# A four-sample transformer decoder layer on eight cores: samples 2 and 3 begin inside the last FFN stages, in the memory of the raw weights

## The chip, the cores and the metric

The kernel runs on one Trainium2 chip, on all 8 NeuronCores, each with its own four samples of the batch of 32. The metric is the device time in microseconds of the slowest core. TensorE (PE in the profile) multiplies into eight PSUM banks; VectorE (DVE), ScalarE (ACT) and GpSimd (POOL) do the rest; SyncE (SP) issues all transfers.

## The reference

Each sample is x (256 tokens x 256 channels) with a context of 77 x 256. All in float32:

```python
x = x + attn(layernorm(x), Wqkv, bqkv, Wout, bout)        # 16 heads of 16; rope on q and k; softmax over 256 keys
x = x + xattn(layernorm(x), ctx, Wq, Wk, Wv, Wo, ...)     # 16 heads, softmax over 77 keys
x = x + ffn(layernorm(x))
# ffn: nodes -1..5; for c in 0..5, with earlier nodes a, b, d:
#   q, k, v = ew[c,:] * (nodes[a|b|d] @ We[e] + be[e]);  nodes[c] = act_w[c] * mha_8heads(q, k, v) + q
#   out = layernorm(nodes[5], ln_g, ln_b)
```

So a sample is a chain of eight attention stages, here called SELF (0), CROSS (1) and the six FFN stages 2 to 7.

## The kernel before

Every sample goes through its eight stages in order; two samples are in work at a time, each with its own set of buffers (a slot: samples 0 and 2 use slot 0, samples 1 and 3 slot 1). The weights stay in SBUF for all four samples. While samples 0 and 1 are in their first stages, the kernel also fuses pairs of FFN weights (We times Wq, Wk or Wv), from units that arrive by DMA in four places of memory (`node_t`).

What runs when is written out by hand, or rather by a planner, in one string `ORDER` of 1,777 steps. `PLAN` is its list, and every engine walks it and issues the steps that are its own, in this order; semaphore waits do the rest. A step is named by kind, sample, stage and part: `S2.0.3` is the fourth group of scores of sample 2 in SELF, and `@62` are the PSUM banks that it takes. The kinds:

- `LOADX`, `LOADC`, `LW`, `LT`, `LU`, `STORE`: transfers of x, context, weights, tables, FFN units, output, all on SP's one queue.
- `LNS`, `LNP`, `LNN` (DVE, POOL, DVE): layer norm in three steps; `TR`/`TRE` (PE/ACT): its transpose and the copy to `h_t`. `TR0.0@1+16` has 16 products of the identity matrix with itself ahead of it, which compute nothing.
- `Q`/`QB`, `K`, `V` (PE): projections. In SELF the queries then go through rope: `QI` (ACT) copies them out with the bias, `QX` (DVE) shuffles the halves, `QC` and `QS` (POOL) multiply by cosine and sine, `QA` (DVE) adds; `KI`, `KX`, `KC`, `KS`, `KA` do the same for the keys, and `KH` (ACT) deals them to heads.
- `S` (PE): scores, for their maxima only; `SM` (ACT) copies half of them, `MX` (DVE) takes the maxima, `NM` (POOL) splits them, `MT` (PE) and `MR` (ACT) turn them into rows. `ST` (PE): scores again, less the maxima; `EX` (ACT): exponent; `PV` (PE): times the values. `CM`, `CG`, `RC`, `NR`: merging and normalizing; `PA`, `PS`: row sums in FFN stages; `OA`, `OB` (PE): output products; `XB` (POOL) and `XA` (DVE): bias and residual; `WP0`, `WP1` (DVE): weights of SELF and CROSS dealt by heads out of `w_qkv` and `w_x` into `w_qk` and `w_xqk`; `RB`, `FU`, `FB`, `BT`, `NB` (PE): set-up products; `FA`, `FC`, `FN` (DVE): last norm.

The first steps of a sample share memory with other work of their slot: the normed x lies in `n_tok`, which is also the place of the rope's input, of the tile sums `PA` of FFN stages and of the merged sums; the rope's products lie in `pair_sums` and `v_full`. Hence the queries' and the keys' rope follow one another (`KI` waits for `QC` and `QX`, `KX` and `KC` for `QA`), and a later sample's layer norm waits until the last stage of the sample before it in the slot has made its sums:

```python
elif k == "LNN":
    if j == SELF and b >= SLOTS:
        ... dve.wait_ge(sem["sums_ready"], count)   # ("PS", b - SLOTS, LAST, last_group(LAST))
```

All four inputs pass through one buffer `x_next`, so `LOADX1` waits for `XB0.0`, and that for `RB0`, whose weights come by DMA. `KH` of sample 2 waits for the last `ST` of sample 0, since `k_heads` is one per slot. In the order, S2.0.0 stands behind all of stage 7 of sample 1 but its output product.

Of the kernel before, what the change touches and what calls it, by code (L numbers as in the profile page):

```python
# [228 lines left out]
LOADX0 LW0 LT0 LW2 LW3 LT1 LNS0.0 CL0 LNP0.0 WP0 LNN0.0 SG0 TR0.0@1+16 RB0@6 TRE0.0 Q0.0@1 RE0 XB0.0 QB0.0 K0.0@2 QI0.0 LOADX1  # L229
LW1 QX0.0 QC0.0 QS0.0 KI0.0 LU0 RB1@7 LOADC1 QA0.0 V0.0@5 LU1 WP1 LOADC0 KC0.0 LU3 LU2 KX0.0 WS0 K1.1@0 KS0.0 VE0.0 WS1  # L230
K0.1@1 KA0.0 LNS1.0 KH0.0 LU5 LW6 RE1 LNP1.0 KI0.1 S0.0.0@42 KI1.1 LU4 LNN1.0 SM0.0.0 MX0.0.0.0 TR1.0@7 TRE1.0 S0.0.1@02
MX0.0.0.1 WS3 Q1.0@7 MX0.0.1.0 SM0.0.1 NM0.0.0 LU7 QB1.0 WS5 MX0.0.1.1 S0.0.2@02 QI1.0 LU9 NM0.0.1 K1.0@6 SM0.0.2
MX0.0.2.0 QC1.0 WS2 QX1.0 XB1.0 MT0.0.0@2 LU6 MX0.0.2.1 S0.0.3@04 KI1.0 LW5 QS1.0 MR0.0.0 MX0.0.3.0 SM0.0.3 LOADX2
ST0.0.0@62 QA1.0 ST0.0.1@40 EX0.0.0.1 MX0.0.3.1 KC1.0 EX0.0.0.0 FU7@2 KX1.0 NM0.0.2 WS9 NM0.0.3 KS1.0 PV0.0.0@3
EX0.0.1.0 FE7 LU13 FU4@6 KA1.0 EX0.0.1.1 KH1.0 MT0.0.1@1 PV0.0.1 FE4 MR0.0.1 ST0.0.2@04 CM0.0.0 CG0.0.0 FB0@2 EX0.0.2.0
LU11 BR0 EX0.0.2.1 LU8 S1.0.0@60 ST0.0.3@42 SM1.0.0 MX1.0.0.0 PV0.0.2@0 EX0.0.3.0 MX1.0.0.1 EX0.0.3.1 S1.0.1@64 NM1.0.0
PV0.0.3 SM1.0.1 MX1.0.1.0 V1.0@2 CM0.0.1 MX1.0.1.1 RC0.0.0 CG0.0.1 NM1.0.1 S1.0.2@64 VE1.0 NR0.0.0 S1.0.3@20 SM1.0.2
RC0.0.1 MX1.0.2.1 MT1.0.0@4 FU8@5 MR1.0.0 WS6 NR0.0.1 OB0.0.0@4 SM1.0.3 LU10 MX1.0.2.0 OB0.0.1 KH0.1 MX1.0.3.0 NM1.0.2
ST1.0.0@06 FE8 FU13@2 EX1.0.0.0 XA0.0 LNS0.1 EX1.0.0.1 ST1.0.1@04 MX1.0.3.1 LNP0.1 LNN0.1 PV1.0.0@3 EX1.0.1.0 NM1.0.3
FE13 FB2@6 EX1.0.1.1 XB0.1 MT1.0.1@1 LU17 BR2 TR0.1@2 LW4 PV1.0.1 TRE0.1 Q0.1@6 CM1.0.0 QB0.1 MR1.0.1 CG1.0.0 ST1.0.2@04  # L240
QH0.1.1 RC1.0.0 FU17@2 QH0.1.0 EX1.0.2.1 EX1.0.2.0 S0.1.2@46 FE17 MX0.1.2.1 ST1.0.3@02 MX0.1.2.0 PV1.0.2@6 EX1.0.3.0 SC5
NM0.1.2 V0.1@7 NR1.0.0 EX1.0.3.1 S0.1.0@04 PV1.0.3 MX0.1.0.1 FU11@3 MX0.1.0.0 CM1.0.1 NM0.1.0 VE0.1 CG1.0.1 KH1.1
MT0.1.0@7 MT0.1.1@1 FB1@2 MR0.1.0 FE11 RC1.0.1 ST0.1.0@64 LU12 BR1 LU15 OB1.0.0@3 MR0.1.1 EX0.1.0.0 NR1.0.1 EX0.1.0.1
ST0.1.1@06 PV0.1.0@5 EX0.1.1.0 OB1.0.1 EX0.1.1.1 WS12 PV0.1.1 XA1.0 ST0.1.2@60 LNS1.1 CM0.1.0 FU10@3 EX0.1.2.0 CG0.1.0
LNP1.1 EX0.1.2.1 ST0.1.3@06 LNN1.1 LU14 RC0.1.0 LU16 PV0.1.2@2 SC2 XB1.1 LOADC2 EX0.1.3.0 LNS2.0 TR1.1@5 EX0.1.3.1
V1.1@4 TRE1.1 FE10 PV0.1.3 Q1.1@5 CM0.1.1 QB1.1 CG0.1.1 FU15@0 QH1.1.0 NR0.1.0 RC0.1.1 VE1.1 NR0.1.1 S1.1.0@26 QH1.1.1
OB0.1.0@5 MX1.1.0.1 OB0.1.1 MX1.1.0.0 FU16@1 XA0.1 NM1.1.0 LNS0.2 S1.1.2@24 FE16 LNP0.2 FU14@6 MX1.1.2.1 LNN0.2
MX1.1.2.0 MT1.1.0@1 TR0.2@7 MR1.1.0 FE15 NM1.1.2 ST1.1.0@24 TRE0.2 XS0 SC3 MT1.1.1@1 EX1.1.0.1 OA0.2@7 EX1.1.0.0 MR1.1.1
FE14 ST1.1.1@02 SC0 EE0.2.1 EE0.2.0 PV1.1.0@6 EX1.1.1.0 FB3@7 EX1.1.1.1 Q0.2@1 PV1.1.1 ST1.1.2@24 CM1.1.0 QB0.2
EX1.1.2.1 CG1.1.0 K0.2@0 QH0.2.1 EX1.1.2.0 BR3 RC1.1.0 QH0.2.0 ST1.1.3@46 NR1.1.0 KH0.2 BT0@1 EX1.1.3.0 PV1.1.2@0  # L250
S0.2.0@42 EX1.1.3.1 PV1.1.3 MX0.2.0.0 V0.2@6 CM1.1.1 BE0 SM0.2.0 CG1.1.1 BT1@1 K0.3@7 MX0.2.0.1 RC1.1.1 NR1.1.1 NM0.2.0
OB1.1.0@0 KH0.3 FB4@5 VE0.2 MT0.2.0@7 OB1.1.1 BR4 MR0.2.0 S0.2.1@62 XA1.1 BE1 LNS1.2 ST0.2.0@40 SM0.2.1 MX0.2.1.0 LNP1.2
K0.4@2 EX0.2.0.1 LNN1.2 EX0.2.0.0 MX0.2.1.1 TR1.2@6 PV0.2.0@0 TRE1.2 PA0.2.0.1 NM0.2.1 PA0.2.0.0 OA1.2@3 LNP2.0
# [1497 lines left out]
```

## Time and profile before

| | |
|---|---|
| median of 3 runs | 619.51 us (618.65 to 620.31) |
| profiled execution | 620.83 us, span 619.0 us on the slowest core (core 7); cores 612.6 to 619.0 us |
| busy | PE 581.0 us (94%), DVE 407.6 (66%), ACT 388.8 (63%), POOL 117.5 (19%) |
| DMA | 17.44 MB, nearly all in the first 108 us |

The views take the slowest core. A matmul in float32 counts as two records. "PEclk" is the granted clock of TensorE as a share of 2.4 GHz: 0.5 is 1.2 GHz. A row of the table of stretches has: from:to in us, its length, the busy us (and instructions) of PE, PEld, DVE, ACT and POOL, PEclk, the busy share of the DMA engines, GB/s.

### The profile page before, as it was taken

The numbers are of one execution on the slowest core, as the hardware profiler recorded it, in microseconds if no ns is written. First come the engines' busy times: TensorE is split into PE (matmuls) and PEld (weight loads), VectorE is DVE, ScalarE is ACT, GpSimd is POOL, SyncE is SP. The second block draws the span as 40 slices with busy tenths as digits, with TensorE's granted clock in tenths as the row PEclk, the third lists the DMA queues.
The fourth block names the chain that finished last, engine by engine and source line by source line (L and its number), as shares of the span: only waits on it lengthen the run. The fifth ranks groups of instructions, "written<-read, shape, count | busy, mean of one in ns | idle before, by whom it ended". The sixth has DMA issues, their size and how long they took to land.

```text
span 619.0 us, 22358 instructions; the slowest of 8 cores (612.6 to 619.0 us)
## 1 busy us (share of the span) xinstructions
PE 581.0 (94%) x10088; PEld 339.5 (55%) x10088; DVE 407.6 (66%) x744; ACT 388.8 (63%) x689; POOL 117.5 (19%) x251
## 2 busy tenths in 40 slices
...
DMA packets 10422, 17.44 MB, mean 28 GB/s; under 512 B 2776, under 2 KB 6104, under 8 KB 10200
## 3 DMA queue, kind: packets, MB, share of 16 engines
...
q14 instruction: 15, 0.12, 0.1%
HBM read 14.97 MB, written 1.05 MB: 26 GB/s over the span
## 4 chain that ended last, share of the span: by engine, by line
PE 80%; DVE 6%; ACT 6%; DMA 3%; SPq 2%; issue 2%; POOL 1%; DVEq 0%; POOLq 0%; ACTq 0%
PE banks L1366 43%; PE banks L1360 37%; ACT probs L1002 2%; DMA node_t<-in_units 2%; DVE neg_max L1258 2%; DMA row_out<-in_bout 1%; ACT late_scores L1042 1%; SPq L746 1%; PE banks L1501 1%; DMA out_y<-x_tok 1%; DVE context_t L1293 1%; SPq L743 0%; ACT k_heads L942 0%; POOL x_tok L809 0%; DVE node_t L1344 0%
## 5 line engine op out<-in xcount | busy, mean ns | idle before, releaser
L1002 ACT ACTIVATE probs<-banks 128x1024 f32<-128x1024 f32 (+1 forms) x160 | 145.4, 938 | 37.1 <-PE banks L1360 35.9
L840 POOL TENSOR_TENSOR neg_max<-neg_max 128x8 f32<-128x8 f32 (+1 forms) x144 | 36.0, 251 | 353.0 <-DVE neg_max L1258 315.8
L1258 DVE TENSOR_REDUCE neg_max<-banks 128x4 f32<-128x1024 f32 x64 | 78.1, 1222 | 35.3 <-PE banks L1360 35.2
L1042 ACT ACTIVATE late_scores<-banks 128x1024 f32<-128x1024 f32 x64 | 65.5, 1023 | 44.7 <-PE banks L1360 43.3
L1360 PE MATMUL banks<-k_heads,q_heads 32*128 32x256 f32 (+1 forms) x1152 | 81.4, 397 | 7.0 <-ACT k_heads L942 2.9
L1360 PE MATMUL banks<-q_heads,k_heads 32*128 32x256 f32 (+1 forms) x1152 | 83.5, 398 | 4.1 <-DVE context_t L1272 1.3
L1258 DVE TENSOR_REDUCE neg_max<-late_scores 128x4 f32<-128x1024 f32 x64 | 77.5, 1212 | 6.2 <-ACT late_scores L1042 6.0
L1360 PEld LDWEIGHTS banks<-k_heads,q_heads 32*128 32x128 f32 x1152 | 52.9, 188 | 34.8 <-issue 18.9
L1360 PEld LDWEIGHTS banks<-q_heads,k_heads 32*128 32x128 f32 (+1 forms) x1152 | 51.5, 179 | 34.5 <-issue 15.2
L1304 DVE TENSOR_TENSOR n_tok<-probs 128x512 f32<-128x512 f32 x48 | 33.1, 689 | 34.4 <-ACT probs L1002 22.2
L1360 PE MATMUL banks<-probs,v_full 128*32 128x256 f32 x768 | 50.7, 382 | 0.1
L1366 PE MATMUL banks<-edge_t,w_n 128*32 128x256 f32 x768 | 48.0, 380 | 0.2 <-ACT edge_t L1065 0.2
L1304 DVE TENSOR_TENSOR pair_sums<-probs 128x512 f32<-128x512 f32 x48 | 33.0, 687 | 22.9 <-ACT probs L1002 20.9
L1366 PE MATMUL banks<-node_t,w_n 128*32 128x256 f32 x768 | 46.0, 380 | 0.1
L1366 PE MATMUL banks<-context_t,w_n 128*32 128x256 f32 x640 | 40.5, 381 | 0.0
L1366 PE MATMUL banks<-h_t,w_n 128*32 128x256 f32 x640 | 39.7, 392 | 0.0
L1289 DVE TENSOR_TENSOR probs<-banks,context_t 128x256 f32<-128x256 f32 x48 | 20.2, 421 | 29.0 <-ACT context_t L1031 28.8
L1366 PE MATMUL banks<-w_n,node_t 128*32 128x256 f32 x640 | 38.4, 380 | 0.3 <-ACT probs L1002 0.3
L986 ACT ACTIVATE max_rows<-banks 128x256 bf16<-128x256 f32 x64 | 24.5, 383 | 19.5 <-PE banks L1366 18.8
L1360 PEld LDWEIGHTS banks<-probs,v_full 128*32 128x32 f32 x768 | 22.6, 109 | 20.4 <-issue 4.3
L1366 PEld LDWEIGHTS banks<-edge_t,w_n 128*32 128x32 f32 x768 | 24.0, 110 | 17.4 <-issue 1.4
L1366 PEld LDWEIGHTS banks<-node_t,w_n 128*32 128x32 f32 x768 | 23.3, 110 | 18.2 <-DVE node_t L1319 1.9
...
## 6 DMA issues: line engine op xcount, KB each, us to landing
...
```

Source lines behind the costliest of these rows:

```text
L746: sp.dma_start(dst, source).then_inc(sem[f"tables_loaded{a[1]}"], 16)
L840: done(pool.tensor_tensor(max_columns(s, j, g, n), max_columns(s, j, g, n - 1), upper_columns(s, j, g, n - 1), ALU.subtract), "max_split", ...
L986: done(act.activation(max_rows[s][:, a[3], :], bank_of(("MT", b, j, a[3]))[:, 0:T], ACT.Copy), "max_rows_kept", a)
L1002: done(act.activation(probs_of(b, j, g, p)[0:rows, :, 0:kt, :] .rearrange("p c k t -> p c (k t)"), psum[0:rows, b0:b0 + 2, 0:kt * T], ACT. ...
L1042: done(act.activation(late_scores[s][:, :, :], psum[:, b0:b0 + 2, :], ACT.Copy), "late_kept", a)
L1258: last = dve.reduce_max(maxima, scores.rearrange("p c (q t) -> p c q t", q=QT), AX_X, negate=True)
L1289: done(dve.tensor_tensor(product, sums, inverse, ALU.mult), "newton_in", (a, "product"))
L1293: done(dve.scalar_tensor_tensor(context, product, 2.0, context, op0=ALU.subtract, op1=ALU.mult, reverse0=True), "normalized", a)
L1304: done(dve.tensor_tensor(added(s, p), both[:, :, 0, :], both[:, :, 1, :], ALU.add), "tiles_added", a)
L1360: return nc.tensor.matmul(bank_ap, lhs, rhs, start=start, stop=stop, **kw)
L1366: last = nc.tensor.matmul(out_ap[r:min(r + ROWS, rows), :], lhs[:, r:min(r + ROWS, rows)], rhs, start=start, stop=stop, skip_group_check=True)
L1501: last = nc.tensor.transpose(bank_of(a)[:, d * T + q * P:d * T + (q + 1) * P], n_tok[s][:, q, d * P:(d + 1) * P], ident[:, :])
```

## The change

1. Own buffers: `key_in` and `key_turned` for the keys' rope (so it can run beside the queries'); for samples 2 and 3 the normed x goes into `w_x[:, 0]`, the queries' rope into `w_qkv[:, 0:2, 0:512]` (raw weights, no longer read once dealt by heads). Input 1 is loaded straight into `x_tok1`, input 3 into `w_x[:, 1]` after `WP1`, input 2 into `x_next` after `XB0.0`. So LNN2.0 and LNN3.0 no longer wait for the slot before them.
2. `KC` moves from POOL to DVE (4 instructions); `EX` of a SELF stage gets a wait for `NR` of the stage 7 before it in its slot.
3. A new order of the same 1,777 steps, with new PSUM banks; the 16 identity products are gone.

```diff
+        key_in = sb("key_in", [P, KC, T])
+        key_turned = sb("key_turned", [P, KC, T])
+        def input_of(b):
+            return x_tok[1] if b == 1 else w_x[:, 1, :, :] if b == 3 else x_next
+        def normed_of(b, j):
+            return w_x[:, 0, :, :] if j == SELF and b >= SLOTS else n_tok[b % SLOTS]
+        def query_rope(b):
+            if b >= SLOTS:
+                return [w_qkv[:, n, 0:2 * D].rearrange("p (k t) -> p k t", k=KC) for n in (0, 1, 0)]
+            return halves(n_tok[b % SLOTS]), halves(v_full[b % SLOTS]), pair_sums[b % SLOTS][:, :, :]
...
             elif k == "LNN":
-                if j == SELF and b >= SLOTS:
-                    if unmet(dve, "proj_ready", count := reached(a, "proj_ready", ("TR", b - SLOTS, FFN0))):
+                if j == SELF and b > SLOTS:
+                    if unmet(dve, "proj_ready", count := reached(a, "proj_ready", ("TR", b - 1, SELF))):
                         dve.wait_ge(sem["proj_ready"], count)
-                    if unmet(dve, "sums_ready", count := reached(a, "sums_ready", ("PS", b - SLOTS, LAST,
-                             last_group(LAST)))):
-                        dve.wait_ge(sem["sums_ready"], count)
...
+            elif k == "KC":
...
+                done(dve.tensor_tensor(key_in[:, :, :], key_in[:, :, :], cos_t.unsqueeze(1).to_broadcast([P, KC, T]),
+                                       ALU.mult), "keys_cos", a)
```

The beginning of the order, before and after (banks left out, as are some steps):

```
before: LOADX0 LW0 LT0 LW2 LW3 LT1 LNS0.0 CL0 LNP0.0 WP0 LNN0.0 SG0 TR0.0(+16) RB0 TRE0.0 Q0.0 ... QB0.0 K0.0 QI0.0 LOADX1 LW1
        ... RB1 ... V0.0 ... K1.1 ... K0.1 ... S0.0.0 ... TR1.0 ... S0.0.1 ... Q1.0 ... K1.0
after:  LOADX0 LW0 LOADX1 LT0 CL0 LNS0.0 LW2 LNP0.0 LW1 LNN0.0 WP0 TR0.0 TRE0.0 LNS1.0 LU1 Q0.0 LU3 LW3 QB0.0 LNP1.0 SG0 K0.0
        ... TR1.0 ... V0.0 ... RB0 ... Q1.0 LU5 KA0.0 V1.0 QA0.0 KH0.0 ... S0.0.0 ... S0.0.1 ... K1.0 ... WP1 RB1 ... LOADX3 ... LU2
```

And the middle, where the pairs change:

```
before: ... ST0.7.0 ... Q1.7 ... S1.7.0 ... TR2.0 ... Q2.0 ... K2.0 K2.1 ... PV1.7.0 ... OA1.7 ... PV1.7.1 S2.0.0 S2.0.1 ... TR3.0 Q3.0
        ... S2.0.2 K3.0 ... V2.0 ... S2.0.3 ... PV2.0.0 ... S3.0.0 ... S3.0.3 ... TR2.1 ... S2.1.0 ... S3.1.0 ... TR2.2
after:  ... S0.6.0 K2.1 (stage 6) ... TR2.0 Q2.0 K2.0 (stage 6) ... S0.7.1 ... ST0.7.1 TR3.0 KH2.0 K3.0 QA2.0 S2.0.0 ... S2.0.1 ... S2.0.2
        ... Q1.7 ... S1.7.0 ... S2.0.3 ... V3.0 V1.7 ... PV1.7.0 ... S3.0.0 ... PV1.7.1 ... S3.0.3 ... TR2.1 ... S2.1.0 K3.1 ... S3.1.0 ... TR2.2
```

## Rows read from the trace of the kernel before

**Rows 1.** Busy time in stretches of core 7's span, in time order.

```profile
0.66:10.20 9.54, 6.26 (x32) 6.09 (x32) 6.53 (x24) 1.28 (x1) 1.68 (x5) 1.00 0.61 142
10.20:17.00 6.80, 2.35 (x21) 1.33 (x25) 0.64 (x2) 0.60 (x1) 0.00 (x0) 0.82 0.85 155
17.00:29.70 12.70, 8.21 (x180) 5.03 (x173) 5.53 (x14) 6.10 (x12) 7.77 (x7) 0.90 0.63 168
29.70:34.00 4.30, 4.12 (x28) 2.93 (x32) 2.88 (x4) 2.85 (x7) 0.13 (x1) 0.50 0.57 92
34.00:108.00 74.00, 72.74 (x1229) 41.63 (x1222) 57.49 (x125) 51.75 (x89) 16.45 (x35) 0.99 0.41 134
108.00:310.00 202.00, 201.11 (x3658) 120.00 (x3660) 129.51 (x209) 129.98 (x231) 31.08 (x74) 1.00 0.01 2
310.00:326.00 16.00, 14.62 (x288) 8.44 (x284) 13.61 (x27) 10.34 (x18) 8.45 (x10) 1.00 0.12 35
326.00:372.00 46.00, 40.45 (x672) 23.22 (x667) 37.02 (x70) 35.46 (x57) 12.63 (x27) 1.00 0.04 10
372.00:404.60 32.60, 25.12 (x420) 12.07 (x413) 21.57 (x61) 20.40 (x50) 6.82 (x15) 0.99 0.01 2
404.60:418.60 14.00, 13.98 (x197) 7.36 (x198) 5.04 (x15) 4.43 (x10) 0.89 (x2) 0.79 0.01 2
611.00:619.00 8.00, 0.91 (x20) 0.26 (x8) 5.62 (x18) 0.00 (x0) 2.35 (x4) 0.77 0.19 66
```

**Rows 2.** Timeline of the start: start us, us, what, [idle before, releaser].

```profile
8.37 1.14 DVE L1154 COPY w_qk<-w_qkv 128x512 f32<-128x512 f32 x2 [1.10 <-DMA b_v<-in_bqkv]
10.21 0.66 PE L1501 MATMUL banks<-ident,n_tok 128*128 128x128 f32 x4 [1.33 <-DVE n_tok L1209]
12.29 0.29 DVE L1216 TENSOR_REDUCE rope_sign<-turn 128x1 f32<-128x128 f32 x1 [2.13 <-DMA tables<-in_sine]
15.30 1.93 PE L1360 MATMUL banks<-w_out,b_v 128*32 128x256 f32 x16 [4.43 <-DMA row_out<-in_bout]
16.98 4.15 PE L1366 MATMUL banks<-h_t,w_qk 128*32 128x256 f32 x64
20.94 1.05 PE L1360 MATMUL banks<-w_x,b_xv 128*32 128x256 f32 x16
21.81 1.91 PE L1366 MATMUL banks<-w_qkv,h_t 128*32 128x256 f32 x32
22.93 0.69 DVE L1239 TENSOR_TENSOR q_heads<-v_full,pair_sums 128x512 f32<-128x512 f32 x1 [1.84 <-POOL v_full L829]
23.54 1.06 DVE L1149 COPY w_xqk<-w_x 128x1024 f32<-128x1024 f32 x1
23.77 1.98 POOL L821 TENSOR_TENSOR pair_sums<-n_tok,tables 128x512 f32<-128x512 f32 x1 [0.87 <-DVE q_heads L1239]
29.70 2.09 PE L1360 MATMUL banks<-k_heads,q_heads 32*128 32x256 f32 x16 [1.53 <-ACT k_heads L942]
```

**Rows 3.** Timeline of the middle: the slot change, and the first products of the FFN.

```profile
320.79 1.28 POOL L809 TENSOR_TENSOR x_tok<-x_next,row_out 128x512 f32<-128x512 f32 x1 [1.11 <-DMA out_y<-x_tok]
321.09 1.28 DVE L1293 SCALAR_TENSOR_TENSOR context_t<-probs,context_t 128x256 f32<-128x256 f32 x1
325.74 1.15 PE L1360 MATMUL banks<-k_heads,q_heads 32*128 32x256 f32 x16 [1.38 <-ACT k_heads L942]
375.44 0.42 DVE L1293 SCALAR_TENSOR_TENSOR context_t<-n_tok,context_t 128x256 f32<-128x256 f32 x1
404.62 1.09 PE L1501 MATMUL banks<-ident,n_tok 128*128 128x128 f32 x4 [0.90 <-DVE n_tok L1209]
405.64 1.94 PE L1366 MATMUL banks<-w_x,context_t 128*32 128x256 f32 x16
407.35 5.21 PE L1366 MATMUL banks<-h_t,w_n 128*32 128x256 f32 x64
```

**Rows 4.** Groups of instructions by line, from the page of the profile.

```profile
L1258 DVE TENSOR_REDUCE neg_max<-banks 128x4 f32<-128x1024 f32 x64 | 78.1, 1222 | 35.3 <-PE banks L1360 35.2
```

More of the change, by code:

```diff
@@ L228 @@
 ORDER = """
[L229 to L253, printed above, removed]
@@ L304 @@
-PV3.0.2@0 STORE1.1 EX3.0.3.0 CG3.0.0 LOADC3 TR2.1@2 EX3.0.3.1 RC3.0.0 PV3.0.3 XB3.0 NR3.0.0 K3.1@1 CM3.0.1 KH2.1 XB2.1
-CG3.0.1 OB3.0.0@7 TRE2.1 Q2.1@5 RC3.0.1 QB2.1 KI3.1 NR3.0.1 QH2.1.1 KH3.1 OB3.0.1 QH2.1.0 S2.1.0@04 XA3.0 V2.1@6 LNS3.1
-VE2.1 MX2.1.0.1 LNP3.1 S2.1.2@26 V3.1@5 LNN3.1 MX2.1.0.0 TR3.1@4 XB3.1 MX2.1.2.1 TRE3.1 VE3.1 NM2.1.0 Q3.1@4 MX2.1.2.0
-MT2.1.0@5 QB3.1 NM2.1.2 MR2.1.0 ST2.1.0@26 QH3.1.1 QH3.1.0 EX2.1.0.1 ST2.1.1@04 EX2.1.0.0 MT2.1.1@6 EX2.1.1.0 PV2.1.0@7
-MR2.1.1 S3.1.0@02 EX2.1.1.1 PV2.1.1 MX3.1.0.0 CM2.1.0 MX3.1.0.1 ST2.1.2@40 CG2.1.0 NM3.1.0 EX2.1.2.1 EX2.1.2.0 S3.1.2@20
@@ L354 @@
-PV3.7.1@0 FA2 PS3.7.1 NR3.7.0 OA3.7@4 RC3.7.1 NR3.7.1 OB3.7.0 LNS2.7 OB3.7.1 FC2 LNP2.7 FA3 LNS3.7 FN2.1 LNP3.7 FN2.0
-STORE2.1 FC3 STORE2.0 FN3.1 FN3.0 STORE3.1 STORE3.0
+LOADX0 LW0 LOADX1 LT0 CL0 LNS0.0 LW2 LNP0.0 LW1 LNN0.0 WP0 TR0.0@0 TRE0.0 LNS1.0 LU1 Q0.0@6 LU3 LW3 QB0.0 LNP1.0 SG0
+K0.0@3 QI0.0 LNN1.0 LT1 QX0.0 QC0.0 TR1.0@2 LU0 KI0.0 QS0.0 LOADC0 V0.0@5 TRE1.0 KX0.0 LOADC1 KC0.0 KS0.0 RB0@2 WS1
+Q1.0@4 LU5 KA0.0 V1.0@3 QA0.0 KH0.0 RE0 VE0.0 S0.0.0@60 VE1.0 QB1.0 SM0.0.0 MX0.0.0.0 WS3 S0.0.1@20 MX0.0.0.1 K1.0@5 LU7
@@ new lines @@
+MX0.0.1.0 SM0.0.1 NM0.0.0 QI1.0 WP1 RB1@3 KI1.0 QC1.0 S0.0.2@60 WS0 MX0.0.1.1 K0.1@2 LU4 MX0.0.2.0 SM0.0.2 NM0.0.1
+LOADX3 K1.1@5 XB0.0 LU2 KI0.1 MT0.0.0@4 RE1 S0.0.3@60 MR0.0.0 MX0.0.2.1 KI1.1 WS5 ST0.0.0@24 MX0.0.3.0 SM0.0.3 LU9
+EX0.0.0.1 KX1.0 ST0.0.1@60 KC1.0 KS1.0 EX0.0.0.0 MX0.0.3.1 EX0.0.1.0 PV0.0.0@2 NM0.0.2 KA1.0 FU7@3 EX0.0.1.1 NM0.0.3
+QX1.0 KH1.0 LNS3.0 MT0.0.1@6 QS1.0 PV0.0.1 MR0.0.1 FE7 WS2 FB0@5 XB1.0 ST0.0.2@60 CM0.0.0 BR0 LU6 LU11 WS9 QA1.0 FU4@5
+CG0.0.0 EX0.0.2.0 LU13 EX0.0.2.1 S1.0.0@26 LU8 FE4 LW5 RC0.0.0 ST0.0.3@40 MX1.0.0.0 SM1.0.0 LOADX2 EX0.0.3.0 MX1.0.0.1
@@ new lines @@
+PV0.0.2@6 S1.0.1@24 NR0.0.0 EX0.0.3.1 NM1.0.0 SM1.0.1 PV0.0.3 MX1.0.1.0 S1.0.2@04 CM0.0.1 MX1.0.1.1 FU13@7 CG0.0.1
+SM1.0.2 NM1.0.1 MX1.0.2.0 RC0.0.1 MT1.0.0@3 OB0.0.0@6 MR1.0.0 NR0.0.1 WS6 ST1.0.0@20 FE13 OB0.0.1 EX1.0.0.1 MX1.0.2.1
+EX1.0.0.0 S1.0.3@40 XA0.0 NM1.0.2 ST1.0.1@26 SM1.0.3 MX1.0.3.0 KH0.1 FB2@0 LNS0.1 PV1.0.0@1 LU17 LU10 MX1.0.3.1 LNP0.1
+FU8@5 EX1.0.1.1 LNN0.1 NM1.0.3 EX1.0.1.0 BR2 TR0.1@4 XB0.1 PV1.0.1 TRE0.1 Q0.1@0 CM1.0.0 MT1.0.1@2 QB0.1 CG1.0.0 MR1.0.1
+ST1.0.2@26 QH0.1.1 RC1.0.0 FU17@1 EX1.0.2.0 NR1.0.0 EX1.0.2.1 FE8 V0.1@4 QH0.1.0 FE17 S0.1.2@62 VE0.1 LOADC2 ST1.0.3@04
```

296 lines of the change are left out of this document (169 added, 127 removed).

## The prediction

> **What bounds the kernel now.** I read the page first: TensorE is busy for 581.0 of 619.0 us, so the time is its useful work plus what it loses, and only a loss can be won back. The table of stretches shows where it loses [rows 1]. In 108 to 310 us it is idle for 202.00 - 201.11 = 0.9 us, and from 418.6 to 611 us it is as full: two samples in FFN stages fill it, and no reordering gains there. The losses are three. At the start, up to 34 us: 0.66 us ahead of the first stretch, all 9.54 us of that (3.28 idle and 6.26 of identity products), 4.45, 4.49 and 0.18 idle, in all 19.3 us. In the middle, 310 to 404.6 us, where samples 2 and 3 are in SELF and CROSS: 1.38 + 5.55 + 7.48 = 14.4 us. At the end, behind 611 us, 7.1 us. To this comes work at half clock: the stretch from 29.7 to 34 us was granted 0.50 and does in 4.12 us what full clock does in 2.06; the first 16 records of set-up take 1.93 us where the same kind takes 1.05 at full clock, and 64 of Q and K 4.15 where twice 1.91 is 3.8 [rows 1, 2]: 3.2 us at the start. In the middle the transpose takes 1.09 instead of 0.66, the next 16 records 1.94 instead of 1.05, the next 64 5.21 instead of 3.8 [rows 2, 3]: 2.7 us. So a start of 22.5 us of loss, a middle of 17.1, an end of 7.1.
>
> Then the timelines say what ends these waits. At the start the transpose of sample 0 runs at 10.21, but Q0.0 only at 16.98: RB0 stands ahead of it in the order and waits 4.43 us for a bias row, at the tail of the queue [rows 2]. S0.0.0 comes at 29.70, behind 1.53 us of waiting for the keys, whose rope ran behind the queries' [rows 2]. In the middle the same wait, 1.38 us, stands ahead of S2.0.0 at 325.74 [rows 3]; after it no engine is full: PE, DVE and ACT are busy for 40, 37 and 35 us of the 46 up to 372, and for 25, 22 and 20 of the 32.6 up to 404.6 [rows 1]. These are two chains of dependent steps that leave holes; only other work fills holes.
>
> **The start, step by step.** The products with the identity go: 6.26 us of busy PE that nobody waits for, since DVE's copies for WP0 wait for DMA until 8.37 anyway; by itself worth nothing. LNN0.0 now stands ahead of WP0 and needs only x0, so its two instructions come before 8.37 and the transpose too. WP0 ends at 8.37 + 1.14 = 9.5 (w_qkv is ahead of the new LOADX1 in SP's queue, so I leave its landing), and Q0.0, no longer behind RB0, starts at about 9.6 instead of 16.98. Behind it come K0.0, TR1.0, V0.0, RB0, Q1.0, V1.0: 3.8 + 0.66 + 1.91 + 1.05 + 3.8 = 11.2 us at full clock. RB0's row landed by 15.3; with x1 (256 KB) ahead of it, at the 155 to 168 GB/s of these stretches [rows 1], 1.6 us later, 17, and RB0 starts later than that. Sample 1 can fill in because its input no longer waits for XB0.0. The tables (waited for until 12.29) come at about 13.8. From there the rope: QI, then the two ropes side by side. The keys' one ends in KH at about 21, S0.0.0 follows V1.0 at about 23 instead of 29.70.
>
> Loss up to there: 9.6 less the useful 0.66 of the transpose, 8.9 us, and 1 us of small waits. The clock: with no work ahead of it, I take TR0.0 and the first 32 records at half clock, 0.43 + 1.9 = 2.3 us. Both ends: 0 if full clock is granted as in the first stretch (1.00, with the products) [rows 1], 2.3 + 2.1 = 4.4 if the phase at 0.50 between 29.7 and 34 comes back as well. **The clock rule.** The row: TR0.0 took 0.66 us behind the identity products, the transpose at 404.62, behind a thin stretch, 1.09 [rows 2, 3]. The Trainium skill (TensorE: Matmul & The Clock Gate, What's actually happening) says the same from the other side: the default is the throttled state, and activity releases it, so removing warming products speaks against this change. By the row of RB0 their effect was gone by 15.3, before the projections; by the rule the new start would pay for its own warming, which the 2.3 us hold already.
>
> Then what is given back later. Work that filled PE in 31 to 60 us is now done ahead of 23 (Q1.0, V1.0: 3.8 us), while a SELF stage costs DVE eight maxima of 1.22 us, 9.8 us [rows 4]; and 256 KB of x3 and x1 each push the FFN units back by 1.6 us at the rates above. LOADX3 also waits for WP1 (about 26 us, as w_x lands 4 to 5 us later than before), with LU2, LU9 and all later units behind it on SP; up to then some 5 MB are queued, which at 168 GB/s last until 30 us, so the queue does not run dry. If it does, the fusing products are late by the whole gap. Bounds of this term: 1.3 us (the present loss in 34 to 108 [rows 1] with nothing added) to 6 us more (all work pulled ahead leaves a hole); I take 3 us more. New loss: 8.9 + 1 + 2.3 + 3 = 15.2 against 22.5: **7.3 us won**, ends 3 and 10.
>
> **The middle, step by step.** Moved under stages 6 and 7 of samples 0 and 1: LNN, TR, Q, K and rope of sample 2, TR, K, Q of sample 3, K2.1. Their PE work is the same wherever it stands, so it pays only where it lies beside a hole or shortens a chain. The first is the 1.38 us ahead of S2.0.0: gone. What counts more is the text of the order: S2.0.0 now starts behind the last ST of sample 0, which KH2.0 must still await, and stage 7 of sample 1 (about 16 us of PE work: 202/12, for some 12 sample-stages in 108 to 310 [rows 1]) now runs beside SELF of sample 2 instead of before it. The holes of SELF are 5.55 us for two samples; sample 2's half, 2.8, fills, sample 3's stays. CROSS keeps its two samples side by side and its 7.48 us, and FFN begins from the same kind of thin stretch, so the 2.7 us at half clock stay. **4.2 us won.** Ends: 0, if the holes only move behind 372, and 11, if all holes in SELF and two thirds of CROSS fill. POOL's and SP's queues: STORE0 and XB2.0 are later but nobody waits; LOADC2 and LOADC3 go out long before they are needed.
>
> **KC on DVE and the new wait.** Four products leave POOL (1.28 us for one of this size) for DVE (0.69), which has room (37 of 46 us) [rows 1 to 3]. **The port rule.** The row: a DVE instruction that normally takes 0.42 took 1.28 next to a POOL instruction of 1.28 that began 0.3 us earlier, and POOL's cosine product took 1.98 next to DVE's copy for WP1 [rows 2, 3]. The Trainium skill (SBUF — State Buffer, Who interferes with whom) gives the reason: a DVE instruction with two SBUF inputs contends with a GpSimd instruction that reads SBUF, and one waits for the other's end. KC with its two inputs is such a one, beside KS and QS. By it the sum would be 0.6 us smaller, once, for sample 0. By the rows 0 to 0.9 us per KC; on the path that is sample 0's alone, and V1.0 covers it. Taken: 0. The `EX` wait for NR of stage 7: both are steps of the slot that lie far apart in the order; 0, up to 0.5 us. The end: FC2 and FN2.1 ahead of FA3 cost DVE 1.3 us while PE makes OB3.7: 0, up to 0.5 either way.
>
> **The sum.** 620.8 - 7.3 - 4.2 = 609.3 us for the profiled time; the median was 1.3 below its profiled run, so **608.0 us**. Ends of the forecast: start 3 to 10, middle 1 to 8: 601.5 to 615.5.
>
> **Rivals.** (1) Forecast: both losses shrink. 0.65. (2) Only the start pays, and the holes of the middle move to where sample 3 is alone: middle 0, start 3 to 6: 613.5 to 616.5, about 615. For it: S2.0.0 is still gated by the last ST of sample 0, and DVE and ACT are each at 75 to 80% in SELF [rows 1]. Against it: 16 us of other work beside it. 0.13. (3) The middle closes nearly wholly, 11 to 14 us, with 8 from the start: about 599. For: PE has more work than either other engine there. Against: CROSS, with the most holes, is not touched. 0.07. (4) The change is used up: within 0.3% (1.9 us, about what a measurement of this kernel can tell from no change), 617.6 to 621.4: unit loads late behind LOADX3 and the half clock take the start back. 0.07. (5) Slower, by one mechanism: **samples 2 and 3 fall out of step.** S3.0.0 now comes a whole stage 7 after S2.0.0. If 3 lags so far that their CROSS stages run one after the other, each may take from half the pair's 32.6 us to all of it [rows 1], 0 to 32 us more, middle 16: 620 + 16 - 12 = 624. It decides from a lag that costs over 12 us. For: the lag in the order. Against: K3.1 and S3.1.0 stand just behind S2.1.0 and S2.1.2. 0.08.
>
> **Range and chances.** 600.5 to 616 us: the forecast's ends and most of (2); left out are (3) below, (4) and (5) above. Faster by over 0.3%: 0.85, within: 0.07, slower: 0.08.
>
> **What would show it.** Right: Q0.0 at about 9.6 us, S0.0.0 at 21 to 24, PE idle up to S0.0.0 of about 10 us; idle of 2 to 4 us more between there and 100; the wait ahead of S2.0.0 gone, no hole of PE while stage 7 of sample 1 runs beside S2.0.x; CROSS with 6 to 8 us idle and half clock behind it. Wrong: Q0.0 held by w_qkv or the clock at 0.50 for far more than 4 us; PE waiting for units (DMA node_t) in 30 to 60 us; holes in SELF of sample 3 over 6 us; or a lag that leaves PE idle for over 10 us in CROSS.

## The result and the profile after

The changed kernel takes **601.19 us** (median, 598.85 to 603.3), the kernel before beside it on the same chip 619.91; the ratio is 0.9698, 95% interval 0.9669 to 0.9726. The gain is 18.7 us; 11.5 were predicted, and 601.2 lies just inside the low end of the range of 600.5 to 616. The profiled execution took 599.72 us (span 597.9 on core 0; the other cores 595.3 to 596.2), 21.1 us less than that of before. In the experiments below, executions in which part of the chip ran at a lower clock are left out (in one of the kernel before, four cores had a mean granted clock of 0.81); that takes two of four from `middle_alone` and three of four from `rb0_late`.

The stretches of core 0 after the change, columns as in [rows 1]:

```profile
0.66:8.00 7.34, 0.00 (x1) 0.03 (x1) 5.38 (x22) 1.28 (x1) 1.68 (x5) 1.00 0.73 156
8.00:10.50 2.50, 1.08 (x4) 0.68 (x4) 1.25 (x3) 0.60 (x1) 0.00 (x0) 1.00 0.39 123
10.50:22.00 11.50, 11.46 (x168) 6.39 (x168) 5.94 (x17) 4.86 (x10) 5.40 (x5) 1.00 0.90 252
22.00:34.00 12.00, 11.38 (x235) 7.58 (x236) 10.38 (x12) 11.39 (x22) 3.70 (x7) 1.00 0.43 124
34.00:108.00 74.00, 72.25 (x1231) 40.38 (x1226) 54.15 (x127) 51.32 (x92) 17.14 (x36) 1.00 0.46 127
108.00:300.00 192.00, 191.01 (x3508) 114.72 (x3504) 125.52 (x204) 125.83 (x224) 33.51 (x70) 1.00 0.01 2
300.00:325.00 25.00, 24.84 (x439) 14.25 (x428) 21.41 (x35) 16.66 (x29) 4.18 (x14) 1.00 0.01 2
325.00:367.00 42.00, 37.44 (x636) 20.99 (x628) 36.74 (x75) 31.04 (x54) 10.68 (x22) 1.00 0.05 15
367.00:392.00 25.00, 22.65 (x384) 11.77 (x384) 15.89 (x50) 18.63 (x43) 5.41 (x11) 1.00 0.01 2
392.00:400.00 8.00, 7.57 (x124) 4.21 (x124) 3.77 (x13) 2.87 (x7) 2.99 (x5) 1.00 0.01 2
400.00:589.00 189.00, 187.74 (x3344) 110.39 (x3339) 122.45 (x182) 125.06 (x215) 27.17 (x70) 1.00 0.01 2
```

Up to 34 us TensorE now idles 0.66 + 7.34 + 1.42 + 0.04 + 0.62 = 10.1 us, against 19.3 before, where 6.26 us of identity products are counted as lost. In the middle, where samples 2 and 3 begin, it idles 0.16 + 4.56 + 2.35 + 0.43 = 7.5 us, against 14.4. The FFN stretches are as full as before. The start on TensorE, with the copy of the weights on DVE (start us, us, what, [idle before, releaser]), to be read against [rows 2]:

```profile
8.00 1.09 PE L1542 MATMUL banks<-ident,n_tok 128*128 128x128 f32 x4 [8.00 <-DVE n_tok L1233]
9.25 1.14 DVE L1181 COPY w_qk<-w_qkv 128x512 f32<-128x512 f32 x2 [1.40 <-DMA b_v<-in_bqkv]
10.54 5.58 PE L1407 MATMUL banks<-h_t,w_qk 128*32 128x256 f32 x64 [1.45 <-DVE w_qk L1181]
18.38 1.05 PE L1401 MATMUL banks<-w_out,b_v 128*32 128x256 f32 x16
21.97 1.15 PE L1401 MATMUL banks<-k_heads,q_heads 32*128 32x256 f32 x16
```

Q0.0 starts at 10.54 us instead of 16.98, RB0 (18.38) waits for nothing, and S0.0.0 starts at 21.97 instead of 29.70, at full clock where it had run at half (1.15 us instead of 2.09). Only the transpose (1.09) and part of the first 64 records (5.58 for some 3.8) run at half clock: 0.43 + 1.8 = 2.2 us. The column PEclk says 1.00 for these two stretches; the half clock is read from the durations. The other seven cores start Q0.0 at 9.83 us, without the wait for b_v, and S0.0.0 at 20.7 to 22.0. The middle, the same view, against [rows 3]:

```profile
354.13 0.66 PE L1542 MATMUL banks<-ident,n_tok 128*128 128x128 f32 x4
370.33 0.66 PE L1542 MATMUL banks<-ident,n_tok 128*128 128x128 f32 x4
384.55 0.66 PE L1542 MATMUL banks<-ident,n_tok 128*128 128x128 f32 x4
386.31 1.91 PE L1407 MATMUL banks<-h_t,w_n 128*32 128x256 f32 x32
388.47 1.91 PE L1407 MATMUL banks<-h_t,w_n 128*32 128x256 f32 x32
398.13 0.66 PE L1542 MATMUL banks<-ident,n_tok 128*128 128x128 f32 x4 [0.37 <-DVE n_tok L1233]
```

These are TR2.1, TR3.1, TR2.2 and TR3.2, the transposes that open CROSS and the first FFN stage of samples 2 and 3, and the first FFN products. In the trace of before the same four are:

```profile
368.46 0.66 PE L1501 MATMUL banks<-ident,n_tok 128*128 128x128 f32 x4
381.36 0.66 PE L1501 MATMUL banks<-ident,n_tok 128*128 128x128 f32 x4
404.62 1.09 PE L1501 MATMUL banks<-ident,n_tok 128*128 128x128 f32 x4 [0.90 <-DVE n_tok L1209]
418.53 0.66 PE L1501 MATMUL banks<-ident,n_tok 128*128 128x128 f32 x4
```

Both CROSS stages lay side by side from 381.4 to 404.6 us, 23.3 us; now from 370.3 to 384.6, 14.2 us. CROSS of sample 2 begins beside SELF of sample 3, and that of sample 3 ends beside FFN products. From its transpose to the next stage's, CROSS of sample 2 takes 30.4 us instead of 36.2 and that of sample 3 27.8 instead of 37.2. And the first FFN products take 1.91 us per 32 records: no half clock is left in the middle; the granted clock is 1.00 there on all eight cores.

### The profile page after: what moved, and what is told of

The parts are those of the page before. It is cut to its first block, busy times and chain, and to the rows that moved or that the text cites. A ratio compares the mean times of both kernels' runs of the same rounds, so it can differ in the third digit from the quotient of the medians.

```text
span 597.9 us, 22275 instructions; the slowest of 8 cores (595.3 to 597.9 us)
## 1 busy us (share of the span) xinstructions
PE 569.6 (95%) x10056; PEld 332.3 (56%) x10056; DVE 409.0 (68%) x748; ACT 389.5 (65%) x689; POOL 113.2 (19%) x247
## 4 chain that ended last, share of the span: by engine, by line
PE 84%; DVE 6%; ACT 6%; issue 1%; DMA 1%; POOL 0%; POOLq 0%; SPq 0%; DVEq 0%; ACTq 0%
PE banks L1407 45%; PE banks L1401 39%; ACT probs L1029 3%; DMA b_v<-in_bqkv 1%; ACT late_scores L1069 1%; DVE neg_max L1297 1%; DVE neg_max L1299 1%; PE banks L1542 1%; DVE context_t L1331 0%; DVE n_tok L1330 0%; DVE context_t L1334 0%; DVE x_tok L1367 0%; DVE x_tok L1397 0%; DVE node_t L1375 0%; DVE v_full L1311 0%
## 5 line engine op out<-in xcount | busy, mean ns | idle before, releaser
L1401 PE MATMUL banks<-k_heads,q_heads 32*128 32x256 f32 (+1 forms) x1152 | 79.4, 390 | 3.1 <-ACT late_scores L1069 1.3
L1401 PEld LDWEIGHTS banks<-k_heads,q_heads 32*128 32x128 f32 x1152 | 51.6, 184 | 31.5 <-issue 17.3
L1407 PE MATMUL banks<-edge_t,w_n 128*32 128x256 f32 x768 | 46.4, 380 | 0.0
L1407 PE MATMUL banks<-h_t,w_n 128*32 128x256 f32 x640 | 38.3, 380 | 0.0
L1330 DVE TENSOR_TENSOR probs<-banks,context_t 128x256 f32<-128x256 f32 x48 | 20.1, 420 | 21.1 <-ACT context_t L1058 21.0
## 6 DMA issues: line engine op xcount, KB each, us to landing
w_n<-in_wo_p SPq DMA_DIRECT2D x2, 768.0 KB, 12.9
```

The costliest lines, as they stand in the source:

```text
L1330: done(dve.tensor_tensor(product, sums, inverse, ALU.mult), "newton_in", (a, "product"))
L1401: return nc.tensor.matmul(bank_ap, lhs, rhs, start=start, stop=stop, **kw)
L1407: last = nc.tensor.matmul(out_ap[r:min(r + ROWS, rows), :], lhs[:, r:min(r + ROWS, rows)], rhs, start=start, stop=stop, skip_group_check=True)
```

## The experiments

Each ratio is to the kernel before, measured beside it on the same chip.

**1. The buffers alone.** `buffers_only` is the changed code with the order of before:

```diff
- ... TR0.0@0 TRE0.0 LNS1.0 ... (the new order)
+ ... TR0.0@1+16 RB0@6 TRE0.0 Q0.0@1 ... (the old one; KC right behind KX, QC2.0 and QC3.0 right behind QX)
```

> The new memory places with the order of before (only KC behind KX and, for samples 2 and 3, QC behind QX, as the new places ask; identity products kept). Order theory (the gain comes from where the steps stand): within 2 us of before, 618 to 621.5. Rival (the waits that the shared places forced are the cost): at least 3 us faster, as the ropes run side by side and LNN2.0 no longer waits.

Measured: 621.14 us, ratio 1.0021 (1.0003 to 1.0039). The buffers and KC on DVE gain nothing of themselves; they only permit the order.

**2. KC back on GpSimd.** `kc_pool`:

```diff
 def pool
+            elif k == "KC":
+                done(pool.tensor_tensor(key_in[:, :, :], key_in[:, :, :], cos_t..., ALU.mult), "keys_cos", a)
 def dve
-            elif k == "KC":
```

> The kernel after with KC back on GpSimd, ahead of KS. Theory that the shared port leaves nothing in doing the two side by side (KS took 1.79 us beside DVE's KC): same within 1 us. Rival (DVE has the better time and GpSimd's queue holds QS, KS and NM): 1 to 3 us slower.

Measured: 600.77 us, ratio 0.9692 (0.9675 to 0.9709), as the changed kernel. The first rope of the keys on GpSimd, in `kc_pool` and then after the change (where KC is on DVE from 17.84 us for 0.69):

```profile
17.96 1.28 POOL L849 TENSOR_TENSOR key_in<-key_in,tables 128x512 f32<-128x512 f32 x1 [0.99 <-DVE key_turned L1263]
19.20 1.28 POOL L858 TENSOR_TENSOR key_turned<-key_turned,tables 128x512 f32<-128x512 f32 x1
```
```profile
17.88 1.79 POOL L850 TENSOR_TENSOR key_turned<-key_turned,tables 128x512 f32<-128x512 f32 x1
```

Beside KC, KS takes 1.79 us instead of 1.28, and the chain still ends 0.8 us earlier: doing the two side by side does leave something, against the theory's reason. It is too little to show in the whole: in `kc_pool` S0.0.0 waits 0.70 us for the keys and starts at 22.78 us instead of 21.97.

**3. Three first cuts.** `cut_start`, `cut_tr30` and `cut_tr21` take the new order up to XB1.1 (308 steps), TR3.0 (882) and XA2.0 (1,053), and the old order behind it. Behind the cut every step was given a new PSUM bank by a simple rule (one beside an occupied bank if there is one, of these the one free the longest).

```diff
- ... (new order to the end, its banks)
+ ... XB1.1 | old order without the steps already done, banks given anew
```

> The new order up to XB1.1 (some 105 us, 308 steps), then the steps that are left in the order of before. Order theory: the start's part alone, 9 to 10.5 us faster than before (609.5 to 611). Rival (the start's head start is eaten up by the middle, whose chains don't move with it): 4 us or less.

> The new order up to TR3.0 (882 steps): LNN, TR, Q, K and keys' rope of sample 2 under stages 6 and 7, but stage 7 of sample 1 still before S2.0.0. Order theory: moving the first steps alone gives little beyond cut_start, 0 to 2 us more. Rival (the moved first steps are what pays, as the title of the change says): 4 us or more beyond cut_start.

> The new order up to XA2.0 (1053 steps): S2.0.x beside stage 7 of sample 1; from there, with CROSS, the order of before. Theory that sample 3 running behind sample 2 fills the holes of CROSS: this kernel still lacks 3 us or more of the whole change. Rival (the middle's gain is made in SELF, beside stage 7 of sample 1): within 1.5 us of the whole change.

Measured: 632.8 us (ratio 1.0214, 1.0188 to 1.024), 627.28 (1.0129, 1.01 to 1.0158) and 620.5 (1.0018, 1.0002 to 1.0034). All three end no faster than before, `cut_start` 13 us slower, though they begin as the changed kernel does. Two stretches of `cut_start`, and one of `cut_tr21`:

```profile
0.66:34.00 33.34, 24.43 (x392) 14.65 (x396) 22.75 (x52) 17.60 (x31) 10.48 (x16) 1.00 0.61 170
108.00:310.00 202.00, 195.59 (x3524) 114.00 (x3520) 125.20 (x201) 125.95 (x222) 28.25 (x67) 1.00 0.01 2
345.00:410.00 65.00, 54.23 (x784) 26.67 (x784) 37.88 (x101) 35.02 (x74) 10.08 (x21) 0.84 0.02 6
```

The start of `cut_start` is that of the changed kernel, but its FFN stretch idles 6.4 us where [rows 1] has 0.9. I had changed two things at once, order and banks, so these three say nothing of what the parts are worth; runs 4 and 5 were made for that. One hint is in `cut_tr21`: up to its cut it has order and banks of the changed kernel, and behind it, with CROSS beside CROSS for 28.5 us in the order of before, it idles 10.8 us from 345 to 410 us, at a clock of 0.84.

**4. The start alone, with the old banks.** `start_alone` is `cut_start` again, but all steps behind the cut keep the banks of before, save two:

```diff
- ... XB1.1 | old order, banks given anew (341 of 391 came out different)
+ ... XB1.1 | old order, its own banks but for ST1.1.0 and MT1.1.1
```

> The changed kernel's buffers and its order for the first 308 steps (up to XB1.1, past the first self attention of both first samples, without the identity products); then the order of the kernel before, with its own banks for all but two of the 391 steps that take one (ST1.1.0 and MT1.1.1). Theory (the start is worth its own idle time and half clock, some 10 us, and what follows doesn't take it back): 609 to 611 us, with Q0.0 at 10.5 us, S0.0.0 at 22 us and the stretch 310 to 405 us with the 14 us of idle time of the kernel before, some 10 us earlier. Rival (the order before only fits its own start, and the two gains need each other): 616 us or more, as the earlier cut at this place with newly given banks, 632.9 us.

Measured: 615.02 us, ratio 0.9917 (0.9892 to 0.9942), 5.1 us won, between the two expectations. Its stretches (core 3, span 612.9):

```profile
90.00:100.00 10.00, 8.41 (x153) 5.07 (x152) 9.84 (x23) 2.06 (x4) 5.37 (x10) 1.00 0.36 117
100.00:108.00 8.00, 7.12 (x100) 3.88 (x104) 2.27 (x5) 2.56 (x6) 0.00 (x0) 0.79 0.01 2
308.00:316.00 8.00, 7.59 (x164) 4.58 (x160) 7.93 (x13) 5.41 (x11) 6.46 (x8) 1.00 0.11 36
316.00:362.00 46.00, 40.81 (x660) 23.32 (x652) 37.02 (x67) 34.56 (x54) 10.87 (x24) 1.00 0.02 8
362.00:395.00 33.00, 25.35 (x445) 12.84 (x444) 20.95 (x55) 21.73 (x54) 6.57 (x13) 1.00 0.01 3
395.00:409.00 14.00, 12.36 (x164) 6.21 (x168) 6.28 (x20) 4.95 (x11) 1.05 (x2) 0.76 0.00 1
```

Up to 34 us it idles 9.4 us, as the changed kernel. At the seam of the two orders, 90 to 108 us, it loses 2.0 us more than the changed kernel in idle time (3.75 against 1.75 in 34 to 108) and about 1.5 at a clock of 0.79; the longest wait there is 2.46 us for w_n, which DVE makes (busy for 9.84 us of 90 to 100). The middle is that of before, 7 us earlier: 0.4 + 5.2 + 7.7 + 1.6 = 14.9 us idle, with the half clock behind it (0.76). By these stretches the start is worth 9.7 us, less some 3.5 at a seam that only the experiment has. Beside `cut_start` (632.8) it shows that the same steps in the same order cost 17.8 us more with carelessly given banks.

**5. The middle alone.** `middle_alone` goes the other way:

```diff
- (new order)
+ (old order up to TR0.2, 302 steps, with the 16 identity products) | new order, all its own banks
```

> The changed kernel's buffers with the order of the kernel before up to TR0.2 (302 steps, the 16 identity products kept, the entry into the first FFN stage of sample 0), and from there the order and the banks of the changed kernel. Theory (the middle is worth 14.4 less 7.3 us of idle time and the 2.7 us of half clock, 9 to 10 us, whatever the start was): 609 to 611 us, with some 20 us lost before 30 us as in the kernel before, and 7 us of idle time in the middle. Rival (the predicted sum: 4.2 us): 615 to 616 us. Third (the late order only fits its own start): 618 us or more.

Measured: ratio 0.9894 (0.9864 to 0.9925), 6.6 us; its executions took 614.06 and 613.38 us. In the profiled one the slowest core (0) is held up in the start by RB0's row (5.5 us); the other seven spans are 606.9 to 609.0 us against 612.6 to 619.0 in before: by the median core, 608.3 against 616.9, 8.6 us. The same comparison gives `start_alone` 5.4 us and the changed kernel 21.1. Its middle (core 0):

```profile
310.00:335.00 25.00, 25.00 (x432) 14.60 (x432) 20.22 (x28) 17.01 (x27) 3.64 (x11) 1.00 0.01 2
335.00:377.00 42.00, 38.38 (x656) 21.80 (x651) 36.87 (x77) 32.85 (x56) 9.88 (x20) 1.00 0.05 15
377.00:402.00 25.00, 22.15 (x388) 11.23 (x382) 16.93 (x50) 17.60 (x43) 6.79 (x15) 1.00 0.01 3
```

6.5 us idle and full clock, whatever the start was; at its seam (108 to 120 us) core 0 loses 2.0 us idle and about 1.4 at a clock of 0.86. The predicted 4.2 us for the middle is refuted: even with its seam the kernel gains 4.7 to 8.4 us by its interval, and without the seam the middle would be worth 9 to 10, an estimate from idle time and clock. From TR0.2 on, `middle_alone` has the banks of the changed kernel as well as its order, so it doesn't tell the two apart.

**6. The identity products.** Two kernels: before without the 16 (`nofill_before`), and the changed kernel with 16 (`fill_after`).

```diff
 nofill_before
-... SG0 TR0.0@1+16 RB0@6 ...
+... SG0 TR0.0@1 RB0@6 ...
 fill_after
-... WP0 TR0.0@0 TRE0.0 ...
+... WP0 TR0.0@0+16 TRE0.0 ...
```

> The kernel before without the 16 identity products, nothing else. By its row, TensorE is at half clock at 15.30 with them as well, so: same, within 1 us; TR0.0 1.1 us instead of 0.66. Rival (the products warm the clock for the projections): 1 to 3 us slower.

> The kernel after with the 16 identity products put back ahead of TR0.0. Clock theory: TR0.0 and Q0.0 at full clock, 64 records in 3.8 instead of 5.58 us, and with S0.0.0 behind them on PE 1 to 2 us faster in all. Rival (S0.0.0 waits for the rope and DVE, so PE's projections have slack): same within 0.5 us.

Measured: 621.28 us, ratio 1.0031 (1.0015 to 1.0047), and 622.44 us (all seven executions, 621.2 to 623.2), ratio 1.0045 (1.0029 to 1.0061). In the kernel before the 16 products are worth next to nothing, perhaps 2 us. In the changed one they cost its whole gain, 21 us, for work in which TensorE would only have waited. The stretches of `fill_after` (core 1, span 621.2), and two groups of its matmuls, Q0.0 with K0.0 and V1.0:

```profile
14.00:16.00 2.00, 0.00 (x0) 0.00 (x0) 1.97 (x4) 1.40 (x4) 1.25 (x1) 0.85 0.29 37
16.00:18.00 2.00, 1.78 (x12) 1.11 (x16) 1.97 (x6) 0.60 (x1) 1.12 (x2) 0.51 0.50 107
22.00:34.00 12.00, 11.96 (x204) 6.75 (x200) 6.66 (x6) 9.58 (x16) 3.65 (x6) 0.81 0.35 110
34.00:108.00 74.00, 73.13 (x1076) 40.69 (x1070) 51.90 (x116) 48.49 (x85) 12.44 (x28) 0.81 0.48 137
150.00:170.00 20.00, 20.00 (x304) 11.33 (x300) 12.33 (x20) 11.77 (x22) 2.91 (x6) 0.81 0.01 3
184.00:190.00 6.00, 5.82 (x108) 3.54 (x104) 4.71 (x6) 5.34 (x7) 5.66 (x9) 1.00 0.01 3
10.29 3.66 PE L1407 MATMUL banks<-h_t,w_qk 128*32 128x256 f32 x64 [1.73 <-DVE w_qk L1181]
22.31 2.29 PE L1407 MATMUL banks<-w_qkv,h_t 128*32 128x256 f32 x32
```

What the products were to bring, they bring: 64 records at full clock, 3.66 us from 10.29 on. But from 20 to about 175 us the granted clock stands at 0.81 of 2.4 GHz, neither of the two usual levels, on all eight cores of the profiled execution (mean clock 0.946 to 0.951 on each). In 34 to 108 us TensorE is as busy as after the change (73.13 against 72.25) and does 1,076 matmul records instead of 1,231, 12.6% fewer; over the 155 us that is 20 us, nearly the whole loss. One execution shows the price by itself: in that of 621.8 us, cores 2, 3, 6 and 7 kept a mean clock of 0.993 to 0.997 and have spans of 593.7 to 597.1 us, while the other four, at 0.949 to 0.950, have 618.4 to 620.0. All seven executions have at least four cores at 0.946 to 0.951; in the four of the changed kernel no core is below 0.996.

The Trainium skill (TensorE: Matmul & The Clock Gate, Seeing it yourself) describes a peak-current limiter that takes a die to 13/16 of the clock, 81.2%, when at least three of its cores do dense matmuls, as long as the load lasts. The level agrees with the 0.81 here; that it lasts as long as the load does not, since the clock is back at 1.00 at 184 us under work that is still dense (5.82 of 6.00 us). Nor does it take the whole die in the execution of 621.8 us, where two cores of each die kept their clock; and the same dense work on all eight cores without the 16 products kept 1.00 in every stretch above.

**7. A smaller dose.** `fill4_after`, 4 products instead of 16:

```diff
-... WP0 TR0.0@0 TRE0.0 ...
+... WP0 TR0.0@0+4 TRE0.0 ...
```

> The changed kernel with 4 identity products (not 16) behind TR0.0: 1.5 us of additional matmul work at the start, in time in which TensorE waits anyway. Theory (the granted clock of 0.81 that the 16 brought hangs on how much TensorE does in the first stretch, by degrees): 600 to 603 us, with the clock at 1.00 from 22 to 180 us. Rival (any unbroken work between TR0.0 and Q0.0 brings it): 615 to 623 us, with 0.81 in the same stretches.

Measured: 600.0 us, ratio 0.9685 (0.9654 to 0.9716), and the clock at 1.00 in every stretch from 8 to 300 us. Q0.0 and K0.0 with 4 products:

```profile
9.81 5.38 PE L1407 MATMUL banks<-h_t,w_qk 128*32 128x256 f32 x64 [0.79 <-ACT h_t L904]
```

So 4 products don't bring the 0.81 and 16 do; no number between was run. What brings it stays open. Two things go with it: with 16 the first projections run at full clock (64 records in 3.66 us), with 4 or none they begin at half (5.38, 5.58); and in the kernel before, where 16 did no harm, TensorE was busy for 14.7 of the next 23.8 us [rows 1], while the changed kernel keeps it busy for nearly all.

**8. RB0 later in the old order.** `rb0_late`, since the prediction's story of the start was one wait, RB0's 4.43 us:

```diff
-... TR0.0@1+16 RB0@6 TRE0.0 Q0.0@1 RE0 XB0.0 QB0.0 K0.0@2 ...
+... TR0.0@1+16 TRE0.0 Q0.0@1 QB0.0 K0.0@2 RB0@6 RE0 XB0.0 ...
```

> The kernel before with RB0 (and RE0, XB0.0) behind K0.0 instead of ahead of Q0.0, nothing else. If RB0's wait for its row is what the start lost: Q0.0 at 11.6 instead of 16.98 and 3 to 5 us faster. Rival (tables and later inputs hold the rope and sample 1 cannot fill in): Q0.0 earlier, but under 1.5 us faster.

One execution to compare, 621.23 us, so no interval; the trace says why it gains nothing. TensorE in the start:

```profile
12.33 4.98 PE L1366 MATMUL banks<-h_t,w_qk 128*32 128x256 f32 x64 [0.75 <-ACT h_t L883]
20.48 1.07 PE L1360 MATMUL banks<-w_x,b_xv 128*32 128x256 f32 x16 [2.31 <-DMA row_out<-in_xbo]
27.68 0.74 PE L1366 MATMUL banks<-c_t,w_xqk 128*32 128x77 f32 x32 [4.41 <-DMA c_t<-in_ctx_t]
31.69 2.09 PE L1360 MATMUL banks<-k_heads,q_heads 32*128 32x256 f32 x16 [1.68 <-ACT k_heads L942]
```

Q0.0 comes 4.7 us earlier and S0.0.0 2 us later: the wait went to later transfers in the queue, xbo's row and the context. I read from this that the gain of the start lies in the order of the queue and in sample 1, whose 256 KB now come early enough to fill these places; no run has these two alone.

**9. An attempt at a faster start.** `quick_start`:

```diff
-            [(w_qkv[:, :, :], by_rows(wqkv_t)), (b_v[:, :], bqkv[:, 2, :])],
+            [(b_v[:, :], bqkv[:, 2, :]), (w_qkv[:, :, :], by_rows(wqkv_t))],
-LOADX0 LW0 LOADX1 LT0 CL0 LNS0.0 LW2 ...
+LOADX0 LW0 LOADX1 LT0 LNS0.0 CL0 LW2 ...
```

> The changed kernel with two exchanges at the start: the bias of the values is loaded ahead of the 768 KB of self weights (the copy of the weights waited for it until 9.25 us), and the constants CL0 go behind the first statistics LNS0.0 (which began at 4.79 us, though its input had landed by then). Theory: LNS0.0 at 4.0, Q0.0 at 9.1 to 9.6 instead of 10.54 us, and 1 to 1.4 us off the end, 599.8 to 600.2 us (0.998 of the changed kernel, at the edge of what can be told). Rival (the earlier start is swallowed by a transfer or by another wait behind Q0.0): 601.2 us. Second rival (the denser start brings the clock of 0.81): 610 us or more.

Measured: 599.67 us, ratio 0.9669 (0.9643 to 0.9694); the changed kernel's interval is 0.9669 to 0.9726, and the median core of the profiled executions is 596.6 against 595.8. No gain to be told:

```profile
4.55 0.43 DVE L1216 BATCH_NORM_STATS2 stats<-x_next 128x6 f32<-128x256 f32 x1 [2.07 <-DMA x_next<-in_x]
9.67 1.14 DVE L1181 COPY w_qk<-w_qkv 128x512 f32<-128x512 f32 x2 [1.03 <-DMA w_qkv<-in_wqkv_t]
10.96 5.97 PE L1407 MATMUL banks<-h_t,w_qk 128*32 128x256 f32 x64 [1.09 <-DVE w_qk L1181]
```

On this core (4) the statistics now wait for x0 itself, and the copy for w_qkv instead of b_v: behind each wait stood a transfer. The wait for b_v was also that of core 0 alone: on the other seven cores of the changed kernel Q0.0 started at 9.83 us, and here it starts at 9.63 to 10.98, on six cores behind the copy. So the exchange gained nothing where it was meant to.

## Why the prediction was right on the start and wrong on the middle

**The start: predicted 7.3 us, measured 9.7.** Of the terms of the new loss, the path to Q0.0 was predicted at 8.9 us and took 9.5 on core 0 (TensorE idle up to 10.54, since the copy had to wait for b_v until 9.25; on the other seven cores Q0.0 came at 9.83, for 9.6 predicted); small waits 1, measured 0.66; half clock 2.3, measured 2.2. The mis-sized term is what is given back: 3 us were put down for holes in 34 to 108 us; idle time there went from 1.26 to 1.75 us, 0.5. New loss 12.8 us instead of 15.2. FFN units that were to be late behind 512 KB of input were never waited for, on any core; the longest hole at the seam of `start_alone` is a wait for DVE and not for a unit.

**The middle: predicted 4.2 us, measured 9.6.** This is the step that failed. The 1.38 us ahead of S2.0.0 went, as predicted (0.16 are left in 300 to 325 us). SELF was to lose 2.8 of its 5.55 us and lost 1.0 (the last 13 us of its stretch, from TR2.1 at 354.13, are already CROSS of sample 2). But CROSS, "not touched", went from 7.48 us to 2.35, with 0.43 behind it, and the half clock of 2.7 us, said to stay, is gone. The error was to read the holes of CROSS as its own. They belong to the pair: two samples in the same stage have the same chain and the same holes. The overlap of CROSS with CROSS shrank from 23.3 to 14.2 us, and SELF work on the one side and FFN products on the other fill the rest; with no thin stretch ahead of the FFN, the clock stays at full. `middle_alone` shows the same overlap of 14.2 us, with 6.5 us of idle time behind the old start (7.5 after the change); `start_alone` keeps the old middle, its overlap of 23.3 us and its 14.9. That the shorter overlap is what closes the holes is argued from these traces: no run changes the lag alone, and the rival that the new banks or the place of stage 7 of sample 1 do part of it is untested.

The half clock is less regular than one core shows. In the trace of before all eight cores lose some clock between 326 and 418.6 us, by their clocks 1 to 3 us each; core 7, with 2.7 us by its durations, is at the upper end. In `nofill_before`, behind an equally thin stretch, four of eight lose none; this is its core 7:

```profile
374.00:407.70 33.70, 27.16 (x456) 13.94 (x460) 20.91 (x60) 20.73 (x49) 4.92 (x13) 1.00 0.01 2
```

So a thin stretch can cost the clock and needn't. Without it, after the change and in `middle_alone`, none of the eight cores lost any there.

The total hides this. The sum took 1 to 8 us for the middle, which made 9.6, and 3 to 10 for the start, which made 9.7. That 601.2 lies within 600.5 to 616 all the same is luck: the prediction took the median 1.3 us below its profiled run, as before the change, and it came out 1.5 above; with the offset of before it would have been 598.4. Two roundings in the prediction change nothing: its half clock at the start adds up to 3.3 us and not 3.2, and 202/12 is 16.8 and not 16.

The fifth rival named this mechanism with the sign reversed: samples 2 and 3 do fall a little further apart (16.2 us instead of 12.9 between their transposes into CROSS), and that is a gain. The third rival, 599 us, had the nearer size, with the middle closing; it got 0.07 on the ground that CROSS isn't touched.

**The identity products: "by itself worth nothing".** True where it was tested in the old order (1.0031), and not true in the new one: removing them is a condition of the gain, as `fill_after` loses it all. This was in no rival. The clock was asked only whether it would be half or full. The level of 0.81 is in no row of the kernel before; the page of the Trainium skill that the prediction cites for the cold start has the limiter too. The cold start itself, put at 2.3 us from rows, cost 2.2.

**The smaller ones.** KC on DVE, the buffers: nothing that the whole time shows, as predicted (`kc_pool`, `buffers_only`). The end: 6.7 us instead of 7.1. The sum of the parts by the traces is 9.7 + 9.6 + 0.4 = 19.7 of 21.1 us of profiled time; 1.4 us stay unexplained, about as much as cores of one execution differ. By whole kernels the parts measured 5.4 and 8.6 us on the median core; the 7.1 us that are missing to 21.1 would lie for the greater part at the two seams (3.5 and up to 3.4 us by their stretches), which is an estimate from idle time and clock and not a run of its own.
